# Attention and quantized product on eight cores: the first rows of Wq asked for at once, Q of the first chunks finished first, and products of the identity ahead of the first x

### Which function is being tuned?

```python
xn = _layernorm(x, axis=-1)
# attention, 16 heads of 64, each query sees the last 128 keys
q = (xn @ Wq.T)...; k = (xn @ Wk.T)...; v = (xn @ Wv.T)...
attn = softmax(where(band, q k^T / sqrt(64), -inf))     # chunks of 128: previous + current
s = (attn @ v) @ Wo.T
# quantized product with silu
lhs_scale = absmax(xn, row) / 127;  rhs_scale = absmax(rhs, column) / 127
g = silu(int8(round(xn / lhs_scale)) @ int8(round(rhs / rhs_scale)) * lhs_scale * rhs_scale)
return x + s * g
```

### What was edited?

GpSimd asks for rows 0 and 1 of Wq at once and for the others when the first x has landed. TensorE waits for the identity matrix and multiplies it by itself 24 times into a bank of psc, whose content is not used, 20 times more behind the transposes of chunk 0 and 8 times behind those of chunk 1. It then does all eight rows of Q for chunks 0 and 1, and only then transposes chunks 2 and 3 and does their eight rows.

```diff
--- before.py
+++ after.py
@@ -305,19 +305,25 @@
                         ins = t.matmul(out, e[:, e0 + 128:e0 + 256], vv[c % VR][:, h * 65:h * 65 + 65], start=not both, stop=True)
                     done(ins, "A", c, b)
 
+            def spin(n):
+                for _ in range(n):
+                    t.matmul(psc[:, 0:128], ident[:], ident[:], start=True, stop=True)
+
             four = range(4)
-            for c in (0, 1):
-                t_x("pj", c)
-            qk("Q", 0, four, range(4), arriving=True)
+            t.wait_ge(ident_in, 16)
+            spin(24)
+            t_x("pj", 0)
+            spin(20)
+            t_x("pj", 1)
+            spin(8)
+            qk("Q", 0, four, range(6), arriving=True)
+            for g in four:
+                qk("Q", 0, [g], (6, 7), arriving=True)
             for c in (2, 3):
                 t_x("wide", c)
-            qk("Q", 1, four, range(4), "wide", arriving=True)
-            for kc in (4, 5):
-                qk("Q", 0, four, [kc], arriving=True)
-                qk("Q", 1, four, [kc], arriving=True)
-            for s in range(2):
-                for g in four:
-                    qk("Q", s, [g], (6, 7), arriving=True)
+            qk("Q", 1, four, range(4), "wide")
+            for g in four:
+                qk("Q", 1, [g], range(4, 8))
             qk("K", 0, four, range(4), arriving=True)
             qk("K", 1, four, range(4), "wide", arriving=True)
             for s in range(2):
@@ -1006,8 +1012,9 @@
                 for kc in kcs:
                     p.dma_start(t[:, kc * 1024:(kc + 1) * 1024], src[kc * 128:(kc + 1) * 128, :]).then_inc(w_in[w][kc], 16)
 
+            load_w("q", wq, wq_h, range(2))
             p.wait_ge(x_in[0], 16)
-            load_w("q", wq, wq_h, range(8))
+            load_w("q", wq, wq_h, range(2, 8))
             load_w("k", wk, wk_h, range(8))
             load_w("v", wv, wv_h, range(8))
             rstd(4, 2)
```

### Where does the old version spend its time?

How to read it: one execution, slowest core, us unless ns; L and a number is a source line. 1 busy time by engine, 2 the same in 40 slices (tenths; PEclk the granted TensorE clock), 3 DMA queues, 4 the chain that set the end, 5 groups by cost and what they waited for, 6 DMA issues and landing times.

```text
span 676.2 us, 16975 instructions; the slowest of 8 cores (673.0 to 676.2 us)
## 1 busy us (share of the span) xinstructions
PE 647.1 (96%) x5698; PEld 418.8 (62%) x5764; DVE 442.3 (65%) x943; ACT 345.9 (51%) x480; POOL 187.3 (28%) x277
## 2 busy tenths in 40 slices
PE   2999899999999999999999999999999999999996
PEld 1784476566666666666666666666666666666653
DVE  5447557766666676666667666766766676654476
ACT  3435876355555455555544554555455555544441
POOL 6101580323223332222222222223322322311132
PEclk9999999999999999999999999999999999999999
DMA  8998379555666553546564454656443567542045
GB/s 196 171 193 259 79 85 209 102 98 124 140 141 142 130 97 91 113 134 142 141 135 65 115 131 122 141 141 143 122 75 102 125 142 141 111 126 52 31 124 171
DMA packets 109091, 86.20 MB, mean 127 GB/s; under 512 B 91088, under 2 KB 91600, under 8 KB 109008
## 3 DMA queue, kind: packets, MB, share of 16 engines
q1 hardware_dynamic: 103968, 76.56, 48.6%
q0 software_dynamic: 4608, 8.39, 8.7%
q10 hardware_dynamic: 432, 0.16, 0.1%
HBM read 54.69 MB, written 16.78 MB: 106 GB/s over the span
## 4 chain that ended last, share of the span: by engine, by line
PE 93%; DMA 2%; issue 2%; DVE 2%; ACT 1%; POOL 0%; DVEq 0%; ACTq 0%; POOLq 0%
PE pj L207 46%; PE pj L201 31%; PE psc L284 5%; PE pj L304 3%; PE pj L305 2%; PE psc L201 2%; DMA wq<-wqt 2%; PE psc L207 1%; PE pj L160 1%; PE psc L273 1%; DMA xs<-x 1%; PE pj L254 0%; ACT xnt L787 0%; POOL xr L997 0%; DVE zz L528 0%
## 5 line engine op out<-in xcount | busy, mean ns | idle before, releaser
L997 POOL TENSOR_TENSOR xr<-tt,xr 128x512 f32<-128x512 f32 x63 | 92.1, 1464 | 325.4 <-DVE tt L540 325.3
L825 ACT ACTIVATE ee<-psc 128x1024 bf16<-128x1024 f32 (+1 forms) x128 | 121.2, 1003 | 6.7 <-PE psc L284 6.2
L201 PE MATMUL pj<-xnt,wq 128*128 128x256 bf16 x960 | 116.1, 277 | 3.0 <-DMA wq<-wqt 3.0
L207 PE MATMUL pj<-wo,aot 128*128 128x512 bf16 x474 | 112.4, 379 | 4.2 <-issue 1.4
L207 PE MATMUL pj<-qrhs,qlt 128*128 128x512 bf16 x481 | 113.9, 379 | 1.8
L207 PE MATMUL pj<-wv,xnt 128*128 128x512 bf16 x477 | 112.9, 379 | 1.5 <-ACT xnt L787 0.7
L201 PE MATMUL pj<-xnt,wk 128*128 128x256 bf16 x960 | 112.0, 273 | 0.0
L201 PEld LDWEIGHTS pj<-xnt,wq 128*128 128x128 bf16 x960 | 94.2, 99 | 22.2 <-issue 4.2
L201 PEld LDWEIGHTS pj<-xnt,wk 128*128 128x128 bf16 x960 | 93.0, 98 | 16.8
L517 DVE RECIPROCAL sm<-pj 128x4 f32<-128x4 f32 x128 | 22.6, 177 | 113.0 <-PE pj L305 112.7
L809 ACT CAST vv<-pj 128x512 bf16<-128x512 f32 x60 | 35.0, 593 | 96.4 <-PE pj L207 96.4
(11 more groups left out here) (104 smaller groups left out, 674.1 us busy)
## 6 DMA issues: line engine op xcount, KB each, us to landing
xs<-x SPq DMA_DIRECT2D x32, 512.0 KB, 6.5
xr<-x SPq DMA_DIRECT2D x32, 512.0 KB, 5.2
y<-xr SPq DMA_DIRECT2D x31, 512.0 KB, 5.0
wq<-wqt POOLq DMA_DIRECT2D x8, 256.0 KB, 12.7
wk<-wkt POOLq DMA_DIRECT2D x8, 256.0 KB, 20.7
wv<-wvt POOLq DMA_DIRECT2D x8, 256.0 KB, 32.8
wo<-wot POOLq DMA_DIRECT2D x8, 256.0 KB, 10.6
gg<-rhst SPq DMA_DIRECT2D x3, 512.0 KB, 5.0
```

Of the source, the lines that this page charges most:

```text
L201: ins = t.matmul(p[:, m * 256:(m + 1) * 256], w[:, o:o + 128], xnt[s % 2][:, kc * 256:(kc + 1) * 256], start=(kc == 0 and m == 0), stop=(k ...
L207: return t.matmul(p, src[:, off + kc * step:off + kc * step + 128], w[:, kc * 1024 + h * 512:kc * 1024 + (h + 1) * 512], start=(kc == 0), ...
L825: a.activation(o, i, AF.Exp, scale=0.125).then_inc(exped, 1)
L997: p.tensor_tensor(r, tt[h], r, ALU.add).then_inc(added, 1)
```

### What were the times without the change?

| quantity | before |
|---|---|
| times of three runs | 676.7, 760.46, 800.43 us (median 760.46) |
| the profiled execution | 677.69 us, span of the slowest core 676.2 us |
| cores | 673.0 to 676.2 us, granted clock 0.999 to 1.0 |
| TensorE busy | 647.1 us, 96% of the span |
| VectorE, ScalarE, GpSimd busy | 442.3, 345.9, 187.3 us |
| chain that ended last | 93% TensorE, 2% DMA, 2% issue, 2% VectorE |
| idle of TensorE before products of Wq | 3.0 us, ended by the DMA of wq |

### Faster or slower?

Change in run time: +1.1%.

| quantity | before | after |
|---|---|---|
| undisturbed runs | 676.7 and 677.74 us | 684.06 to 685.46 us, median 684.8 |
| ratio | 1 | 1.0111, 95% interval 1.0099 to 1.0124 |
| span of the slowest core in the profile | 676.2 us | 683.0 us |
| TensorE busy | 647.1 us | 655.7 us |
| idle of TensorE before products of Wq | 3.0 us | 5.2 us |

In some executions the cores of a die show a lower clock throughout (in one of 700.02 us, 0.96 against 1.00 on the other die); such runs, 760.46, 800.43 and 700.02 us of the kernel before and one each of two kernels of the experiments, 785.04 and 788.32 us, are left out of every time, median and ratio here. The spans and the times in the lower rows are those of the slowest core of one profiled execution each, core 2 before and core 7 after. TensorE's busy time includes the 52 products of the identity.

The account below looks back on a forecast made before the run. The prediction took TensorE to be bound by the arrival of Wq in the first 40 us. Copies 4.4 us later, less 1 us absorbed by later waits, gave plus 3.4 us on 676.7: 680.0 us, range 674.0 to 684.5.

Parts of the forecast that it names:

- The last row lands near 26 us in spite of the head start: Loading of Wq: transfers are the same in number, so its last row still lands near 26 us.
- The first x: Start of the kernel: it shares the engines with two rows of Wq and comes perhaps 1 us later.
- The wait for the first two rows goes: TensorE's start: this wait is removed, as is the slow clock of 24 products (2.6 us, half of 5.28).
- The transposes begin near 27 us, 4.4 us later: TensorE, chunks 2 and 3: all eight rows of chunks 0 and 1 come first, so 27 instead of 22.6 us.
- VectorE's chain carries the delay one to one, and TensorE waits for its banks: VectorE's copies, maxima and casts: copies 4.4 us later free K's banks near 43.4 us instead of 39.0; TensorE waits.
- Q end at 36.5 instead of 35.2 us: TensorE, end of Q: after the late transposes all 64 products of chunks 2 and 3, 7 us, remain.
- Waits later on absorb 1 us: Later in the kernel: waits take up some of the 4.4 us delay, so 1 us is taken off.
- Head start and clock together could make it faster: Strongest opposite case: last row of Wq lands by 22 us, clock up, start 4 us shorter, 672.5 us.

### Why the direction was right and the size wrong

The prediction was that the kernel gets slower by 3.4 us, to 680.0 us with a range up to 684.5. It was slower by 1.11% (1.0099 to 1.0124), 7.5 us, at 684.8 us: outside the range, and more than twice the forecast.

**The main cause is the place of the transposes of chunks 2 and 3.** They were moved behind the last row of Wq, which arrives at 24.6 to 26.6 us. With the new order alone in the kernel before, the time was 684.32 us against 677.08. With the old order put back in the changed kernel it was 676.73. With only the two transposes put back behind row 3, and the products left late, it was 679.89: this one move is worth 5 of the 7.5 us. The eight cores of the two profiled executions show the same (us):

| core | before: transposes begin, span | after: last row's products begin | after: transposes begin, span |
|---|---|---|---|
| 0 | 20.66, 674.0 | 24.60 | 26.13, 679.0 |
| 1 | 19.48, 673.0 | 26.28 | 29.22, 682.5 |
| 2 | 22.63, 676.2 | 26.36 | 27.89, 681.6 |
| 3 | 21.60, 675.3 | 25.30 | 28.19, 681.9 |
| 4 | 21.02, 674.4 | 25.76 | 28.70, 681.8 |
| 5 | 19.51, 673.0 | 25.28 | 26.81, 680.0 |
| 6 | 20.52, 674.1 | 25.35 | 26.88, 679.8 |
| 7 | 20.03, 674.8 | 26.62 | 29.26, 683.0 |

From the first of these transposes to the end a core takes 653.3 to 654.8 us before and 652.9 to 653.7 us after. The transposes begin at 20.6 us (median) before and at 28.0 us after, 7.4 us later, and the median span is 7.4 us longer.

The 5 us of the move are two things. About 2 us are TensorE's wait for VectorE's casts, whose chain starts from the copies of the transposes: with the casts put ahead of two maxima, cores with the full clock took 678.5 instead of 680.5 us. The other 3 us are the transposes themselves (1.06 us), the wait for their copies (0.86 us) and waits for ScalarE's casts of Q, which now stand behind the last row.

The other 2.5 us come from TensorE's waiting for rows with nothing else to do. With the transposes early, the cores with a mean clock of 0.999 or more took 675.3 us (median) against 674.7 us before, 0.6 us more, but the slowest core of an execution took 678.3 against 675.5 us, and the slowest core sets the time. A late last row and a clock that falls while TensorE waits both make a core slow; how the 2.5 us divide between them no run shows.

**"The last row lands near 26 us in spite of the head start": right.** Its products began at 24.60 to 26.62 us on the eight cores. The first two rows were asked for 4 us earlier, but the last at 10.1 instead of 10.0 us, and the longest way from issue to landing is 16.4 us in both traces. With the new order but no head start its products began at 24.68 to 26.01 us. The first x, expected 1 us later, came hardly later: VectorE's work on it begins at 5.9 us by the median of the eight cores, against 5.7 us before.

**"The wait for the first two rows goes": wrong on the slowest core.** TensorE still waited 1.09 us for the second row, whose products began at 16.93 us against 17.55 before, and its waits for rows of Wq grew from 3.0 to 5.2 us in all.

**"The transposes begin near 27 us, 4.4 us later": wrong, the largest miss.** On the slowest core they began at 29.26 us, 6.6 us later than the 22.63 us of before, and by the medians of the eight cores 7.4 us later, 28.0 against 20.6 us. This term of the sum was too small in three ways. The step left out what stands between the last row and the transposes: rows 6 and 7 are done group by group, so 14 of the 16 products of these rows wait for the last one. It took the clock to be full there. And it took 22.6 us as the beginning before, which is the latest of the eight cores. The windows of TensorE on the slowest core after (stretch in us, its length, busy time of PE, PEld, DVE, ACT and POOL with counts, granted clock, DMA share, GB/s) show otherwise:

```profile
24.00:25.00 1.00, 0.39 (x4) 0.10 (x1) 0.00 (x0) 0.00 (x0) 0.00 (x0) 1.00 1.10 186
25.00:26.00 1.00, 0.38 (x2) 0.13 (x2) 0.00 (x0) 0.00 (x0) 0.00 (x0) 1.00 1.05 180
26.00:27.00 1.00, 0.38 (x4) 0.37 (x5) 0.00 (x0) 0.00 (x0) 0.00 (x0) 0.99 1.12 174
27.00:28.00 1.00, 1.00 (x8) 0.69 (x6) 0.00 (x0) 0.00 (x0) 0.00 (x0) 0.50 1.18 197
28.00:29.00 1.00, 1.00 (x6) 0.73 (x5) 0.00 (x0) 0.00 (x0) 0.00 (x0) 0.50 1.02 178
29.00:30.00 1.00, 1.00 (x10) 0.89 (x8) 0.00 (x0) 0.00 (x0) 0.00 (x0) 0.50 1.19 176
30.00:31.00 1.00, 0.86 (x11) 0.69 (x9) 0.68 (x2) 0.59 (x2) 0.00 (x0) 0.81 1.08 162
```

From 24 to 27 us, while it waited for rows, TensorE was busy for 0.38 us of each microsecond, and from 27 us it was granted 0.50, that is 1.2 of 2.4 GHz, just when the work behind the last row began. The 14 products took 2.84 us; on cores 0, 2, 5 and 6, which were granted 1.00 there, they took 1.69 us. The page "TensorE: Matmul & The Clock Gate" of the Trainium skill, section "HAM oscillation — how this bites in real kernels", describes a kernel whose waits for DMA between pieces of work make the clock fall, so that each next piece starts slow. The trace of this core agrees, with 0.50 at 27 us behind the gaps, but three cores of the same execution (0, 5, 6) waited up to 1.66 us at a time for rows and kept 1.00.

Four of the eight cores (1, 3, 4, 7) had the low clock behind the last row. Their spans are 656.0 to 656.6 us more than the beginning of that row's products, those of the other four 654.4 to 655.2 us. So the low clock cost such a core 1.7 us, a term that the prediction did not have at all. The mean clock of a core is no measure of it: core 2 had 0.997 because its clock was down from 18 to 22 us, while rows were still arriving, and it paid nothing for that behind the last row.

**"VectorE's chain carries the delay one to one, and TensorE waits for its banks": right as a mechanism, but not the whole of it.** The first maximum began 7.0 us later (31.09 against 24.12 us) and the last pair of casts too (44.70 against 37.74). With the casts ahead of two maxima, TensorE's longest wait behind them (1.40 us) went, and the time fell from 684.8 to 683.54 us. So without this wait most of the slowdown is still there: TensorE's own path behind the last row had grown nearly as long. The prediction had Q end at 36.5 instead of 35.2 us; it ended at 38.8 us.

**"Waits later on absorb 1 us": wrong.** V began 6.5 us later, the output of chunk 0 6.6 us later (127.88 against 121.29 us), and the span of the slowest core was 6.8 us longer. The waits of TensorE between 60 and 130 us look like slack, but what they wait for (casts, maxima, masks) is itself started by TensorE's results, so they moved along. They are almost equal in both traces: 1.4 us ahead of the output of chunk 0, 1.1 us for the parts of ao, 0.7 us for xnt.

**"Head start and clock together could make it faster": not so here.** With the old order, early rows and identity products, the time was 0.9994 (0.9984 to 1.0004) of before. On the slowest cores K began at 32.69 instead of 35.24 us, but that compares the latest of eight cores before with an average one: the medians of the eight cores are 32.5 and 33.0 us. So these two changes shorten the start by some 0.5 us. How much each of them does by itself was not run.

### What carries over to other kernels?

While an input arrives row by row, give TensorE independent work between the rows, and do first what other engines wait for: two transposes that take 1.3 us set the start of 15 us of VectorE's work here. Before counting a later wait as slack that can take up a delay, ask whether what it waits for starts from the delayed engine; if it does, the wait moves along. Count what is queued between the last arrival and the next step, and also at the clock that gaps can leave, not only at the full one. Read the start on all eight cores before taking a number from the slowest: here the same step began 3.2 us apart on them, and the one that was read was the latest.

### What was not expected of the hardware?

The identity products worked as a lift of the clock: eight products of Wq took 1.03 us from 14.80 us on, against 1.86 us before at 14.56 us. But behind gaps in which TensorE was busy 0.38 of the time it was lost again 12 us later (0.50 granted from 27 to 30 us). This differs from core to core with one program: behind the last row four of eight cores had 0.50 and four had 1.00. The arrival of the last row differs too, by 2.0 us between cores, and with the transposes early each core's span was 649.3 to 649.6 us more than that arrival, but for the one whose clock was low behind it (651.0 us). A low clock is paid where TensorE has work queued; on core 2, where it came while rows were still arriving, it cost nothing behind the last row. In the stretch in which the kernel before ran its products at half speed, 24 in 5.28 us from 17.55 us, the record of the granted clock reads 1.00 all the same; there only the durations tell.
